# The first pass of a two-block model: its loop staggered by one more sequence

**Trace summary.** How to read it: one execution, slowest core, us unless ns; L and a number is a source line. 1 busy time by engine, 2 the same in 40 slices (tenths; PEclk the granted TensorE clock), 3 DMA queues, 4 the chain that set the end, 5 groups by cost and what they waited for, 6 DMA issues and landing times. The chain is left out here.

```text
span 3360.7 us, 43893 instructions
## 1 busy us (share of the span) xinstructions
PE 2797.7 (83%) x14520; PEld 1695.6 (50%) x14520; DVE 1790.1 (53%) x3340; ACT 963.9 (29%) x1971; POOL 928.4 (28%) x1480
## 2 busy tenths in 40 slices
PE   4667498888888888539898959999998698999998
PEld 3555255555555555314444435555554686665443
DVE  4444576766666666338787744444442584332223
ACT  2322164444444444201111113333432102222000
POOL 1110034244244244325454402222221002221222
PEclk8788598988988988769899959999998679999998
DMA  3223322122122121022343364455450624433343
GB/s 114 109 110 125 67 56 59 35 69 59 34 69 59 34 69 44 13 103 88 113 150 113 125 173 111 125 150 133 114 138 26 257 76 151 131 127 107 109 141 113
DMA packets 145672, 336.13 MB, mean 100 GB/s; under 512 B 22409, under 2 KB 34889, under 8 KB 135122
## 3 DMA queue, kind: packets, MB, share of 16 engines
q1 hardware_dynamic: 124370, 249.92, 25.3%
q0 software_dynamic: 11904, 37.76, 3.9%
q10 hardware_dynamic: 9216, 46.14, 3.8%
HBM read 195.85 MB, written 136.31 MB: 99 GB/s over the span
## 5 line engine op out<-in xcount | busy, mean ns | idle before, releaser
L307 DVE TENSOR_REDUCE c_at_mx<-c_ps 128x1 f32<-128x512 f32 (+3 forms) x704 | 438.8, 636 | 308.1 <-PE c_ps L231 304.3
L366 ACT ACTIVATE c_at_pt<-c_ps 128x512 f32<-128x512 f32 (+1 forms) x704 | 389.0, 559 | 517.5 <-PE c_ps L250 515.6
L351 POOL TENSOR_SCALAR_AFFINE_SELECT c_at_pt<-c_at_pt 128x128 f32<-128x128 f32 (+2 forms) x704 | 246.0, 354 | 657.0 <-ACT c_at_pt L366 655.2
L307 DVE TENSOR_REDUCE b_at_mx<-b_ps 128x1 f32<-128x512 f32 (+3 forms) x352 | 219.7, 640 | 312.8 <-PE b_ps L231 312.0
L231 PE MATMUL c_ps<-c_at_k,c_at_q 96*128 96x512 f32 (+3 forms) x1024 | 372.6, 418 | 0.0
L1582 PE MATMUL l_ps<-l_wqkv,l_xt 128*128 128x512 f32 x768 | 353.0, 612 | 5.4 <-ACT l_xt L1414 5.4
L250 PE MATMUL c_ps<-c_at_q,c_at_k 98*128 98x512 f32 (+1 forms) x704 | 314.0, 447 | 13.6 <-DMA c_at_q<-c_at_mxl 11.9
L366 ACT ACTIVATE b_at_pt<-b_ps 128x512 f32<-128x512 f32 (+1 forms) x352 | 195.3, 560 | 368.6 <-PE b_ps L254 358.9
L228 PE MATMUL c_ps<-c_mask_b,c_ident_b 128*128 128x128 bf16 (+2 forms) x704 | 191.7, 272 | 106.5 <-DVE c_at_mx L307 56.3
L351 POOL TENSOR_SCALAR_AFFINE_SELECT b_at_pt<-b_at_pt 128x128 f32<-128x128 f32 (+2 forms) x352 | 125.6, 358 | 514.2 <-ACT b_at_pt L366 514.0
L1582 PEld LDWEIGHTS l_ps<-l_wqkv,l_xt 128*128 128x128 f32 x768 | 146.3, 196 | 178.5 <-issue 164.5
(11 more groups left out here) (299 smaller groups left out, 4908.1 us busy)
## 6 DMA issues: line engine op xcount, KB each, us to landing
c_at_q<-q SPq DMA_DIRECT2D x192, 128.0 KB, 3.3
b_at_q<-q SPq DMA_DIRECT2D x96, 256.0 KB, 5.1
b_at_k<-k SPq DMA_DIRECT2D x96, 256.0 KB, 5.7
ye<-m_ye SPq DMA_DIRECT2D x72, 256.0 KB, 2.0
m_h<-h SPq DMA_DIRECT2D x16, 1024.0 KB, 7.3
h<-a_built SPq DMA_DIRECT2D x8, 1024.0 KB, 3.8
q<-a_qh SPq DMA_DIRECT2D x32, 256.0 KB, 2.0
q<-a_ql SPq DMA_DIRECT2D x32, 256.0 KB, 2.3
```

Of the source, the lines that this page charges most:

```text
L307: dve.tensor_reduce(to, of, AX.X, ALU.max, negate=True).then_inc(at.max, 1)
L351: pool.affine_select(diagonal, diagonal, [[0, len(heads)], [1, P]], ALU.is_ge, 0.0, base=0, channel_multiplier=-1).then_inc(at.kept, 1)
L366: act.activation(at.pt[:, x % RING, 0:w], ps[at.t_banks[x % len(at.t_banks)]][:, 0:w], ACT.Exp).then_inc(at.probs, 1)
```

**Old kernel.**

| | us |
|---|---|
| median of 3 runs (lowest, highest) | 3363.05 (3358.96, 3365.48) |
| profiled execution, its own time | 3362.48 |
| its span | 3360.7 |
| PE busy in the span | 2797.7 (83%) |
| DVE busy in the span | 1790.1 (53%) |
| ACT busy in the span | 963.9 (29%) |
| POOL busy in the span | 928.4 (28%) |
| from 46 to 340 us: PE, DVE, ACT busy | 197.4, 131.0, 85.2 of 294.0 |

**Computes.**

```python
x = emb_table[sequences] * sqrt(128) + positional_encoding        # 512 tokens x 128
x = transpose(x); xc = causal_conv(x, conv_w, taps=3) + conv_b    # 128 x 512 each
y0 = concat([x,  einsum('bjt,jk->bkt', softmax(x, axis=1),  spos0)])
y1 = concat([xc, einsum('bjt,jk->bkt', softmax(xc, axis=1), spos1)])
h = concat([y0, y1], axis=1)                                      # 512 x 512 a sequence
n = layernorm(h)
q, k, v = (n @ weight_quant(w).T for w in (wq, wk, wv))           # 512, 128, 128 columns
```

**Change tried.** It starts by building sequences 0 and 1 (with the norm of 0 between them) and making the halves of 0. Turn s of the loop then holds the products of s, the norm, transposes and halves of s+1, and the building of s+2. `xh` and `xl` get two buffers; gathers run one sequence further ahead.

```diff
--- before.py
+++ after.py
@@ -501,8 +501,8 @@
         xpad = sb("xpad", [P, T + TAPS - 1])
         built = [sb(f"built{i}", [P, NT, D]) for i in range(2)]
         x = sb("x", [P, NT, D])
-        xh = sb("xh", [P, NT, T], F32R)
-        xl = sb("xl", [P, NT, T], F32R)
+        xh = [sb(f"xh{i}", [P, NT, T], F32R) for i in range(2)]
+        xl = [sb(f"xl{i}", [P, NT, T], F32R) for i in range(2)]
         qh = sb("qh", [P, NT + 1, T], F32R)
         ql = sb("ql", [P, NT + 1, T], F32R)
         v = sb("v", [P, 2, NT, 4, 32])
@@ -586,10 +586,13 @@
 
                 gather(0)
                 gather(1)
+                norm_pool(pool, nm, power, 0, 0)
+                gather(2)
                 for s in range(B):
-                    norm_pool(pool, nm, power, s, 0)
-                    if s + 2 < B:
-                        gather(s + 2)
+                    if s + 1 < B:
+                        norm_pool(pool, nm, power, s + 1, 0)
+                    if s + 3 < B:
+                        gather(s + 3)
 
             @block.scalar
             def _(act):
@@ -624,9 +627,9 @@
 
                 def upper(s, c):
                     act.wait_ge(xt_psum, s * NT + c + 1)
-                    if s > 0:
-                        act.wait_ge(product_psum, s * PRODUCTS)
-                    act.copy(xh[:, c], ps[X_BANKS[c % 2]][:]).then_inc(hi_ready, 1)
+                    if s > 1:
+                        act.wait_ge(product_psum, (s - 1) * PRODUCTS)
+                    act.copy(xh[s % 2][:, c], ps[X_BANKS[c % 2]][:]).then_inc(hi_ready, 1)
 
                 def upper_product(s, n):
                     m = QK_ORDER[n]
@@ -636,31 +639,36 @@
                     act.activation(qh[:, m], ps[PRODUCT_BANKS[n % 2]][:], ACT.Copy,
                                    scale=wscale[:, 4:5] if m < NT else wscale[:, 1:2]).then_inc(qhi_ready, 1)
 
-                for z in range(2):
-                    take_tokens(0, z)
-                    exponents(0, z)
-                    take_ext(0, z)
+                for s in range(2):
+                    for z in range(2):
+                        take_tokens(s, z)
+                        exponents(s, z)
+                        take_ext(s, z)
+                for c in range(NT):
+                    upper(0, c)
                 for s in range(B):
-                    more = s + 1 < B
-                    upper(s, 0)
-                    upper(s, 1)
-                    if more:
-                        take_tokens(s + 1, 0)
-                        exponents(s + 1, 0)
-                    upper(s, 2)
-                    upper(s, 3)
+                    ahead, build = s + 1 < B, s + 2 < B
                     upper_product(s, 0)
+                    if build:
+                        take_tokens(s + 2, 0)
+                        exponents(s + 2, 0)
                     upper_product(s, 1)
                     upper_product(s, 2)
-                    if more:
-                        exponents(s + 1, 1)
-                        take_ext(s + 1, 0)
+                    if build:
+                        take_ext(s + 2, 0)
+                    if ahead:
+                        upper(s + 1, 0)
+                        upper(s + 1, 1)
                     upper_product(s, 3)
-                    if more:
-                        take_tokens(s + 1, 1)
+                    if build:
+                        take_tokens(s + 2, 1)
+                        exponents(s + 2, 1)
+                    if ahead:
+                        upper(s + 1, 2)
+                        upper(s + 1, 3)
                     upper_product(s, 4)
-                    if more:
-                        take_ext(s + 1, 1)
+                    if build:
+                        take_ext(s + 2, 1)
 
             @block.vector
             def _(dve):
@@ -706,7 +714,7 @@
 
                 def lower(s, c):
                     dve.wait_ge(hi_ready, s * NT + c + 1)
-                    dve.tensor_tensor(xl[:, c], ps[X_BANKS[c % 2]][:], xh[:, c].bitcast(F32), ALU.subtract).then_inc(lo_ready, 1)
+                    dve.tensor_tensor(xl[s % 2][:, c], ps[X_BANKS[c % 2]][:], xh[s % 2][:, c].bitcast(F32), ALU.subtract).then_inc(lo_ready, 1)
 
                 def lower_product(s, n):
                     m = QK_ORDER[n]
@@ -724,37 +732,55 @@
                                                  wscale[:, 2:3], None, ALU.mult)
                     last.then_inc(product_taken, 1)
 
-                for z in range(2):
-                    tokens(0, z)
-                    selection(0, z)
-                    take_selection(0, z)
-                for s in range(B):
-                    more = s + 1 < B
+                def stats(s):
                     dve.wait_ge(h_built, s * 4 + 4)
                     norm_stats(dve, link, nm, built[s % 2])
+
+                def apply(s):
                     if s > 0:
                         dve.wait_ge(xt_psum, s * NT)
                     norm_apply(dve, nm, built[s % 2], x, s, 0).then_inc(x_ready, 1)
-                    if more:
-                        tokens(s + 1, 0)
-                    for c in range(NT):
-                        lower(s, c)
-                    if more:
-                        selection(s + 1, 0)
+
+                for s in range(2):
+                    for z in range(2):
+                        tokens(s, z)
+                        selection(s, z)
+                        take_selection(s, z)
+                    if s == 0:
+                        stats(0)
+                        apply(0)
+                for c in range(NT):
+                    lower(0, c)
+                for s in range(B):
+                    ahead, build = s + 1 < B, s + 2 < B
+                    if build:
+                        tokens(s + 2, 0)
+                    if ahead:
+                        stats(s + 1)
                     lower_product(s, 0)
+                    if ahead:
+                        apply(s + 1)
+                    if build:
+                        selection(s + 2, 0)
                     lower_product(s, 1)
-                    if more:
-                        tokens(s + 1, 1)
+                    if build:
+                        tokens(s + 2, 1)
                     lower_product(s, 2)
-                    if more:
-                        take_selection(s + 1, 0)
+                    if build:
+                        take_selection(s + 2, 0)
+                    if ahead:
+                        lower(s + 1, 0)
+                        lower(s + 1, 1)
                     lower_product(s, 3)
-                    if more:
-                        selection(s + 1, 1)
+                    if build:
+                        selection(s + 2, 1)
+                    if ahead:
+                        lower(s + 1, 2)
+                        lower(s + 1, 3)
                     lower_product(s, 4)
                     take_values(s)
-                    if more:
-                        take_selection(s + 1, 1)
+                    if build:
+                        take_selection(s + 2, 1)
 
             @block.tensor
             def _(pe):
@@ -808,44 +834,49 @@
                     if n < NT + 1:
                         m = QK_ORDER[n]
                         for c in range(NT):
-                            for half, hf in enumerate((xh, xl)):
+                            for half, hf in enumerate((xh[s % 2], xl[s % 2])):
                                 left = wq[:, c, m * P:(m + 1) * P] if m < NT else wk[:, c]
                                 last = pe.matmul(out[:], left, hf[:, c], start=(c + half == 0), stop=(c == NT - 1 and half == 1))
                     else:
                         for t in range(NT):
                             for c in range(NT):
-                                for half, hf in enumerate((xh, xl)):
+                                for half, hf in enumerate((xh[s % 2], xl[s % 2])):
                                     last = pe.matmul(out[:, t * P:(t + 1) * P], hf[:, c, t * P:(t + 1) * P], wv[:, c],
                                                      start=(c + half == 0), stop=(c == NT - 1 and half == 1))
                     last.then_inc(product_psum, 1)
 
-                tokens(0, 0)
-                convolution(0)
-                selection(0, 0)
-                tokens(0, 1)
-                selection(0, 1)
+                for s in range(2):
+                    tokens(s, 0)
+                    convolution(s)
+                    selection(s, 0)
+                    tokens(s, 1)
+                    selection(s, 1)
+                for c in range(NT):
+                    turn_x(0, c)
                 for s in range(B):
-                    more = s + 1 < B
-                    turn_x(s, 0)
-                    turn_x(s, 1)
-                    if more:
-                        tokens(s + 1, 0)
-                    turn_x(s, 2)
-                    turn_x(s, 3)
+                    ahead, build = s + 1 < B, s + 2 < B
```

(24 more changed lines are left out.)

**Forecast.** TensorE's serial waits, and the low clock after them, were taken to bound the first pass. Six periods save 75 us, the seventh 17, lone building loses 18.7: net 73 to 80 of 3363 us, so 3287 us, range 3272 to 3308.

**Outcome.** Change in run time: -2.6%.

The changed kernel takes 3274.01 us (median of 4 runs, 3269.89 to 3279.83) against 3363.38 us before (median of 4): a ratio of 0.9737, 95% interval 0.9719 to 0.9755, or 89 us less.

The account below looks back on a forecast made before the run.

Parts of the forecast that it names:

- What bounds the first pass: First pass: TensorE sets the order, standing still each sequence for norm 7.1 us, lower halves 3.3 us, two selection copies 1.4 us each.
- The low clock costs about 3 us a turn: First-pass turn: after the long wait, transposes of x and first product run at clock 0.57, estimated at 3 us.
- One selection wait grows to 3 us, and the turn is 26 us: First-pass loop: VectorE's added work grows one of two selection waits to 3 us; new period about 26 us.
- The pieces named, 22 + 3 + 1.5: New period: 22 us of TensorE work at full clock, selection waits of 3 and 1.5 us; about 26 us.
- Six periods save 12.5 us each: First-pass loop: six periods, each down from 38.5 to about 26 us, save 75 us together.
- one such turn into the sum, at 17 us: First pass, seventh period: it builds nothing, takes 21 us and saves 17 us.
- The building of sequence 1 stands alone, 18.7 us lost: Ahead of the loop: building sequence 1 alone, as sequence 0 was from 21.06 to 39.71, loses 18.7 us.
- The late store of the built sequence is hidden: First-pass loop: store of s, issued behind values of s-1 and awaited by building of s+2, taken as hidden.
- The strongest way to end slower: First pass: remaining waits keep clock near 0.57, periods 44 us, kernel about 3400 us; chance of slower by over 0.2% 0.03.

**Why the prediction was right, and short by 13 us.**

The prediction was 3287 us, with a range of 3272 to 3308; the kernel took 3274.0 us, near the low end, 89 us faster than before where 76 were forecast. The main cause is the one it named: TensorE no longer stands still once per sequence for norm (7.1 us) and lower halves (2.9 us), and the low clock that followed these waits is gone from three of the five full turns and shorter in the other two. A full turn, one that holds the work of a sequence and the building of a later one, fell from 38.6 to 25.0 us on average.

- **What bounds the first pass.** The claim was that TensorE's waits for the norm (7.1 us a turn) and for the lower halves (3.3 us) set the turn. Held; 3.3 us was the longest of the waits for the halves, and their mean was 2.9. After the change these waits are 0.3 us in all in the loop, and the whole gain of 87.3 us stands at the end of the first pass. With only the building moved ahead and the norm left between the products, the kernel took 3349.4 us: the norm wait was back with 38.3 us (49.4 before), and a full turn took 35.2 to 36.5 us. With the norm beside the products but the halves behind them, it took 3298.3 us and a full turn 28.6 us. So earlier building alone is worth 12 us net, moving the norm beside the products another 51 us, and moving the halves another 24 us, each with the low clock that goes with its wait.
- **The low clock costs about 3 us a turn.** Held as a cost of the turn, 3.2 us, though the row it was read from was misread. The prediction gave 0.57 as the clock after the long wait; that row (169 to 173 us) lies behind the wait for the halves. The clock had fallen to 0.50 in the wait for the norm (at 156 us), stood at 1.00 from 166 to 169 us, and fell again for the first eight products. As a cut in busy time the 3 us were too few: 25.3 us of PE busy a turn became 21.3, not 22. The kernel before, with unread matmuls in both waits, kept the clock at 1.00 and took 35.4 us a turn and 3339.7 us in all: 3.2 us a turn is clock, and the other 10.4 us of the 13.6 gained are waits. Matmuls in the norm wait alone gave 8 us, since the clock then fell in the wait for the halves and 12 products ran low in place of 8.
- **One selection wait grows to 3 us, and the turn is 26 us.** This missed: the longest selection wait grew from 1.7 to 2.0 us. In the turn from 118.6 us, VectorE did statistics and norm between 121.9 and 128.3 us, while TensorE was in products and convolution up to 129.8 us, and the lower halves only after the selection. The pieces named, 22 + 3 + 1.5, make 26.5 and not 26 us; measured at a clock of 1.00 they are 21.3 + 2.0 + 1.1, or 24.4 us. Two of five full turns stood at 0.93 and took 1.4 to 1.6 us more, so the mean is 25.0 us, which is 13.6 us saved in place of 12.5, or 5.7 us over five turns.
- **Six periods save 12.5 us each.** This is the step that failed most. Between the values of 8 sequences lie seven turns, but only five of them hold building in the changed kernel. The sixth (5 to 6) builds nothing and saved 19.2 us, the seventh (6 to 7) holds only products and saved 18.2 us; I had put one such turn into the sum, at 17 us. The sixth turn at 19.2 in place of 12.5 is 6.7 us, the seventh 1.2 us. That the seventh came so near is luck: I had let it fall from 38 to 21 us, and it fell from 31.1 us, since the kernel before built nothing in it either, to 12.9 us. Both ends were 7 to 8 us too high.
- **The building of sequence 1 stands alone, 18.7 us lost.** Held: the values of sequence 0 came 18.2 us later (92.63 against 74.39 us).
- **The late store of the built sequence is hidden.** Held. The store of a built sequence now took 4.9 us to land against 3.8 (medians), and ScalarE waited for such stores for 1.9 us in all; no wait of TensorE names one. The order of stores was not changed in a run of its own.
- **The strongest way to end slower, a clock near half all through, for about 3400 us.** It did not come: the full turns stood at 0.93 or 1.00.

The terms add up: 73.3 us by the prediction's own terms (it allowed up to 80 and said 76), plus 5.7 for the turn, 6.7 for the sixth turn, 1.2 for the seventh and 0.5 for the building make 87.4, against 87.3 measured in the first pass. The last 1.7 us of the 89 in the profiled spans come later, and the runs of one kernel differ by more than that.

The Trainium skill, "TensorE: Matmul & The Clock Gate", section "Part 1: The HAM clock gate", names two states of the gate, 1.2 GHz when TensorE is idle or cold and 2.4 GHz when it is busy. The traces here agree: in stretches of 1 us from 70 to 250 us the granted clock is 0.50 or 1.00, with values between only where it changes (0.55 at 163 to 164 us of the run with matmuls in the norm wait alone), so 0.82 for a turn of the kernel before is a mixture.

**What to carry to other kernels.**

When the engine that sets the pace waits once per turn for a serial chain on other engines, that chain can be put beside its work of the turn before, for the price of one building ahead of the loop (18.2 us here) and a second buffer where the old data is still read; and a wait costs more than its length where a low clock follows it (3.2 us on top of about 10 here). Count the turns by kind, in both kernels: the two turns in which the deeper stagger has nothing left to build saved the most (19.2 and 18.2 us against 13.6). To price the clock, fill every wait with unread matmuls; filling one of two gave 8 of the 20.6 us, since the clock fell in the other.

**What was not expected of the hardware.**

The clock also fell in the changed kernel, in some turns and not in others, after waits that are alike. Single stretches of the turn that began at 143 us, after 2.0 us of PE busy in 2.0 us:

```profile
141.00:143.00 2.00, 2.00 (x20) 2.00 (x20) 0.79 (x2) 0.00 (x0) 0.00 (x0) 1.00 0.18 67
143.00:144.00 1.00, 0.42 (x4) 0.19 (x2) 1.00 (x3) 0.00 (x0) 0.00 (x0) 1.00 1.01 379
144.00:145.00 1.00, 0.47 (x1) 0.31 (x2) 1.00 (x2) 0.00 (x0) 0.00 (x0) 0.89 0.24 88
...
146.00:147.00 1.00, 1.00 (x3) 0.67 (x2) 0.00 (x0) 0.56 (x1) 0.00 (x0) 0.50 1.12 453
```

TensorE had waited only 1.1 us for the selection. The turn before, from 118.6 us, had the same 1.1 us wait and stayed at 1.00; this one stood at 0.93 and took 25.75 us in place of 24.39. In the other full turn at 0.93 the clock fell between 107 and 108 us, after the other wait for a selection, of 1.9 us; three turns had such a wait (1.9 to 2.0 us) and stayed at 1.00. What makes the difference was not found. And transposes follow the clock as matmuls do: eight transposes of x took 1.97 us at the low clock (the kernel before, from 161.67 us) and 1.04 us at the high one (the changed kernel, from 133.34 us).
